# Graph stage: GpSimd negates a unit's row maxima ahead of the sigmoid pass, not behind it

### What is the reference?

```python
Xw = jnp.einsum('hnd,hde->hne', Xh, W)
f1 = jnp.einsum('hnd,hd->hn', Xw, V[:, 0, :, 0])
f2 = jnp.einsum('hnd,hd->hn', Xw, V[:, 1, :, 0])
sig = jax.nn.sigmoid(f1[:, :, None] + f2[:, None, :])
...
local_att = _masked_softmax(local_pattern[None] * sig, lmask)
long_att = _masked_softmax(long_range_pattern[None] * sig, gmask)
att = ALPHA * long_att + (1.0 - ALPHA) * local_att
Xa = jnp.einsum('hij,hjd->hid', att, Xw)
```

### What was edited?

In each unit of the stage but the first ones GpSimd's program had the sigmoid pass first and the negation behind it; now the negation comes first. Operations, buffers and semaphores are the same.

```diff
             def tile_d(i, m, last=False):
                 for h in range(H):
+                    negate_max(i, m, h)
                     if h < 2:
                         sigmoid(i, m, h + 2, True)
                     elif not last:
                         sigmoid(i + 1, m + 1, h - 2, True)
-                    negate_max(i, m, h)
 
...
             for h in range(2, H):
+                negate_max(0, 0, h)
                 sigmoid(1, 1, h - 2, True)
-                negate_max(0, 0, h)
```

### What did one profiled run look like?

The page is one execution under the profiler, slowest core; times in us unless marked ns, Lnnn a source line. Parts: engine busy times, 40 slices in busy tenths (PEclk is TensorE's granted clock), DMA queues, the critical chain, the costliest instruction groups (busy, mean ns, idle before and its releaser), DMA issues.

```text
span 745.2 us, 17855 instructions
## 1 busy us (share of the span) xinstructions
PE 686.9 (92%) x7096; PEld 613.2 (82%) x7096; DVE 564.6 (76%) x952; ACT 438.7 (59%) x570; POOL 232.8 (31%) x183
## 2 busy tenths in 40 slices
PE   8999999999999967999899999998999499999995
PEld 8878888888888856888788888887885499999995
DVE  4768888888888668999999999999986722333235
ACT  4733334334343688999999999999955211211122
POOL 1600000000100145658776878494810000000000
PEclk9999999999999986999999999999999799999998
DMA  7105453533534324787777777777729679999963
GB/s 225 59 20 206 161 179 113 188 150 129 208 113 169 113 85 183 294 320 302 315 299 310 298 285 303 311 291 283 311 96 420 245 282 426 426 426 428 427 296 113
DMA packets 30664, 182.75 MB, mean 245 GB/s; under 512 B 3600, under 2 KB 9104, under 8 KB 9104
## 3 DMA queue, kind: packets, MB, share of 16 engines
q1 hardware_dynamic: 30608, 181.95, 62.2%
HBM read 100.15 MB, written 81.79 MB: 244 GB/s over the span
## 4 chain that ended last, share of the span: by engine, by line
PE 45%; issue 24%; ACT 23%; DVE 5%; POOL 2%; POOLq 0%; DVEq 0%; ACTq 0%
PE banks L930 12%; ACT eb L692 9%; PE banks L903 8%; PE banks L1024 5%; ACT eb_more L692 4%; ACT eb L687 4%; PE banks L1037 4%; PE banks L912 4%; PE bank L903 3%; PE bank L1024 2%; ACT eb_more L687 2%; ACT att L700 2%; DVE eb L1414 1%; PE banks L944 1%; PE banks L885 1%
## 5 line engine op out<-in xcount | busy, mean ns | idle before, releaser
L1037 PE MATMUL banks<-att,xw 128*64 128x128 f32 x2048 | 126.7, 277 | 0.0
L1037 PEld LDWEIGHTS banks<-att,xw 128*64 128x64 f32 x2048 | 111.6, 138 | 10.5 <-issue 10.4
L1422 DVE COPY att<-banks 128x1536 f32<-128x1536 f32 x64 | 112.4, 1757 | 8.3 <-PE banks L1024 6.7
L1414 DVE CUSTOM_DVE_ANT_0 eb<-eb,adjt 128x2048 f32<-128x2048 f32 x43 | 101.9, 2369 | 2.2 <-POOL eb L519 2.2
L930 PE MATMUL banks<-vhl,att_hl 128*128 128x512 f32 (+1 forms) x512 | 101.9, 346 | 0.6 <-ACT att_hl L619 0.6
L519 POOL TENSOR_SCALAR eb<-eb 128x2048 f32<-128x2048 f32 x43 | 82.1, 1910 | 56.0 <-DVE hmax L1414 54.2
L619 ACT ACTIVATE att_hl<-banks 128x512 fp32r<-128x512 f32 x64 | 38.3, 600 | 97.3 <-PE banks L912 96.0
L692 ACT ACTIVATE eb<-eb,hneg 128x2048 f32<-128x2048 f32 x44 | 88.6, 2014 | 2.9 <-POOL hneg L524 2.9
L930 PEld LDWEIGHTS banks<-vhl,att_hl 128*128 128x128 f32 x512 | 80.5, 189 | 11.8 <-DVE x_sb L1315 0.8
L687 ACT ACTIVATE eb<-f2b,fnat 128x2048 f32<-128x2048 f32 x43 | 86.4, 2011 | 0.0
L524 POOL TENSOR_SCALAR hneg<-hmax 128x1 f32<-128x1 f32 x64 | 75.9, 1185 | 9.9 <-DVE hmax L1414 8.9
(11 more groups left out here) (180 smaller groups left out, 1153.7 us busy)
## 6 DMA issues: line engine op xcount, KB each, us to landing
att_dram<-att SPq DMA_DIRECT2D x60, 1024.0 KB, 4.6
ring<-att_dram SPq DMA_DIRECT2D x30, 2048.0 KB, 18.1
adjt<-in_adj SPq DMA_DIRECT2D x16, 1024.0 KB, 6.7
adjm_dram<-msk SPq DMA_DIRECT2D x16, 1024.0 KB, 4.8
adjt<-adjm_dram SPq DMA_DIRECT2D x16, 1024.0 KB, 6.8
x_sb<-in_x SPq DMA_DIRECT2D x4, 512.0 KB, 5.6
out<-ob SPq DMA_DIRECT2D x8, 256.0 KB, 2.2
wqkv<-in_wqT SPq DMA_DIRECT2D x1, 256.0 KB, 4.1
```

The lines of the kernel that those rows point to most:

```text
L1037: last = pe.matmul(bank[4 + KC * b + c][m * E:(m + 1) * E, 0:P], xw[:, j, h * E:(h + 1) * E], att[:, h, j * P:(j + 1) * P], start=(j == 0) ...
L1414: dve.tensor_tensor_reduce(slot(m, h), slot(m, h), adjt[:, b], 1.0, -3.0e38, ALU.mult, ALU.max, hmax[:, b, h:h + 1]).then_inc(hmax_ready, 1)
L1422: dve.tensor_copy(att[:, h, CH:4 * CH].rearrange("p (b n) -> p b n", b=3), banks123[:]).then_inc(attB, 1)
```

### What were the times without the change?

| | before |
|---|---|
| median of 3 runs | 747.22 us (745.67 to 747.74) |
| profiled execution | 747.0 us, span 745.2 us |
| busy over the span | PE 686.9, DVE 564.6, ACT 438.7, POOL 232.8 us |
| busy in the window 350 to 400 us, inside the graph stage | PE 45.27, DVE 48.95, ACT 50.00, POOL 38.37 us |
| granted TensorE clock in that window | 1.00 of full speed |

### What was expected?

ScalarE's 4.36 us beat bounds the graph stage, but VectorE's unit was to become 4.22 + d, about 4.44 with d = 0.2: 0.08 us times some 60 units is 5 us, less up to 1 us gain; 751.5 us, range 747.0 to 756.5.

### Faster or slower?

The edit hardly moved the run time (-0.24%).

The changed kernel takes 745.19 us in the median (744.02 to 745.41, 8 runs), the kernel before 746.93 us (745.67 to 747.74, 8 runs): ratio 0.9976, 95% interval 0.9966 to 0.9987. It is faster, by about 1.8 us. Run again later on another chip it took 744.80 us against 747.19, ratio 0.9964 (0.9949 to 0.9979).

The account below looks back on a forecast made before the run.

Parts of the forecast that it names:

- ScalarE sets the beat of 4.36 us: Graph stage: ScalarE, busy all 50.00 us of window 350 to 400, paces each unit (row tile and head) at 4.36 us.
- VectorE's maximum pass pays for what the sigmoid pass overlaps it, all but 0.15 us: Graph stage: GpSimd's sigmoid pass overlapping VectorE's masked-maximum pass lengthens the latter; of 0.47 us overlap 0.30 was lost.
- d: Graph stage: later start of GpSimd's sigmoid pass behind the negation, estimated at 0.15 to 0.3 us from the negation's 0.20.
- the sum of the prediction: VectorE's unit, readout to readout: 0.24 + 1.90 + d - 0.15, plus 2.23 from its pass's start to the readout.
- VectorE's unit becomes 4.22 us + d: Graph stage: VectorE's time per unit after the change, at least 4.22 + d; 4.42 with d = 0.2, against 4.36.
- about 0.02 more on the average for the statistics: VectorE's statistics step, in some units, raises the 4.42 us unit (d = 0.2) to about 4.44.
- A gain of up to 1 us from the exponential's waits: ScalarE's exponential waited 2.9 us over the kernel, mostly for negated maxima; up to 1 us gain set against the loss.
- The way named as the strongest to the other side: GpSimd starts the sigmoid pass while the negation drains, VectorE's slack absorbs the rest, 2.9 us of waits vanish: 745 us.

### Why was the prediction wrong?

The prediction was 751.5 us, range 747.0 to 756.5, slower; measured were 745.19 and later 744.80 us, faster by 0.24 to 0.36%.

*The main cause of the measured outcome* is ScalarE's wait in the fill of the graph stage, its first units from 273 to 306 us. In the kernel before, the exponential of unit 2 stood idle for 2.37 us until 285.97 us: its negated maxima came from a tiny GpSimd instruction that ran behind a 1.90 us sigmoid pass and so fell into VectorE's next maximum pass, which held it until its end (2.24 us for 128 values). Unit 6 waited 0.54 us in the same way (units are counted from 0). With the negation ahead, no exponential waits, and unit 2's starts at 283.46 us. With the negation ahead in the first eight units alone the kernel took 745.90 us, 1.3 less than the 747.24 us before. With units 2 and 3 alone ahead it took 745.96 us, 1.3 less. With the 56 later units ahead, and units 2 and 4 to 7 behind, it took 747.01 us, 0.2 less, an amount not told from none. With unit 2's single negation put back behind, all others ahead, it took 745.63 us against 744.80 for the full change, and the wait of 2.38 us was back. No loss is set against this gain, because the sigmoid pass was delayed by 0.08 us only and VectorE, at 4.354 us a unit on the average, stayed just under ScalarE's 4.361.

*Point by point:*

- ScalarE sets the beat of 4.36 us: right. After the change the exponentials stand 4.361 us apart, and ScalarE is busy 50.00 us of the window 350 to 400 us.
- VectorE's maximum pass pays for what the sigmoid pass overlaps it, all but 0.15 us: right. With the sigmoid pass pushed back by a second tiny operation they overlapped by 0.73 us (434.58 less 433.85) and the pass took 2.87 us, 0.59 longer than 2.28. The Trainium skill, "SBUF — State Buffer", section "Who interferes with whom", says that a VectorE instruction with two SBUF inputs and a GpSimd instruction that reads SBUF exclude each other, the loser blocking in full. The traces agree on who waits, in both directions: the negation that took 2.24 us, and the maximum pass of 2.87 us. Of the overlap, some 0.14 us cost nothing.
- The sigmoid pass starts later by d, 0.15 to 0.3 us: **this step failed, in size.** It took the negation's own length for the delay. Measured are 0.08 us (0.24 us from readout to sigmoid pass before, 0.32 after). The negation holds GpSimd 0.17 us from its start to the next start, but it begins 0.15 us after the readout, where the sigmoid pass, when it came first, began after 0.24. In the sum of the prediction, 0.24 + 1.90 + d - 0.15 + 2.23, it is d that was too large by 0.12 us a unit.
- VectorE's unit becomes 4.22 us + d, and about 0.02 more on the average for the statistics: right for the plain units, and this is what decided. With d = 0.08 it gives 4.30 us, and 4.29 was read. The average, 4.354 us, is 0.05 above the plain units and not 0.02, which is still under 4.361, so nothing is lost. By the formula the limit was d = 0.14 for a plain unit; by the average 0.007 us a unit were left, so an estimate from these figures puts it near d = 0.09. The forecast sat on its far side either way. With d raised to 0.25 by the second tiny operation the formula says 4.47; 4.46 was read in one unit, 4.49 over 36, and the kernel took 752.82 us, ratio 1.0076. The predicted slowdown is real for a delay 0.17 us longer.
- A gain of up to 1 us from the exponential's waits: the wrong size again. The page had 2.9 us of such waits, and they were named as the bound of the gain; they were then cut to 1 us with no row for it. The measured gain is 1.8 to 2.4 us. Not all of it is from those waits: about 0.3 us come from the steady units, where the prediction had no gain, and unit 2's wait gave 0.83 us in the medians.
- The way named as the strongest to the other side, a hidden delay, VectorE's slack and the 2.9 us of waits gone, at 745 us, came closest: half of the delay is hidden, the slack takes the rest, and the waits are gone. It had little of the chances.

*What stays open:* how the gain divides. Runs of the kernel before spread from 745.6 to 750.4 us, and at the low clock TensorE's transposes of the fill take 2.82 us instead of 1.47 to 1.53 for twelve. Unit 2's wait explains a third of the gain by the medians (0.83 of 2.39 us), and the later units about 0.3 us by the traces; unit 6's wait of 0.54 us came in two traces and not in a third whose negation was behind as well. The rest was not divided further. What unit 2's wait is worth goes by TensorE's clock: with the clock back at 286 and 287 us the traces with and without it differ by 2.04 us at unit 4, with the clock back at 291 and 292 us by 0.11 us. Five of the fifteen runs of the full change took 743.6 to 744.1 us, and the one of them that was traced had TensorE's clock back early. Of the 22 runs with only the first eight units or only units 2 and 3 ahead none was under 745.5 us; why is not known. Whether the earlier start of unit 2 also makes the clock return earlier was not tested.

### What carries over to other kernels?

A delay put in front of a long operation costs its start-to-start time less what the short one starts sooner, and only the part that passes the slack between the second busiest engine's unit and the bound's: here 0.08 us, which used up all but 0.007 of the slack. Write down that limit before choosing the size of the delay, and take it from the average over all kinds of units: the plain unit alone (4.30 against 4.36 us) makes it look roomier than it is. And read where an idle time lies, not only its sum: a wait of 2.4 us in the fill was worth 2.0 us two units on where nothing else held the stage up, and 0.1 us where the transposes at the low clock did. A tiny operation that releases the bounding engine should not be placed where another engine's long pass can lock it out.

### What did the runs show of the hardware?

- A GpSimd instruction on 128 x 1 values took 0.20 us alone and 2.24 to 2.35 us when it came while VectorE's two-input pass ran. The profile counts this as busy time: GpSimd's fell from 232.8 to 170.2 us with the same work.
- The lock also hits tiny VectorE instructions with two SBUF inputs. In the kernel with the second negation the 128 x 4 product of mask and reciprocal took 0.47 us, against 0.16 in the first and last row tile, and ended with the sigmoid pass (441.62 + 1.90 = 443.52 us), while the reciprocal in front of it, with one input, kept its 0.16 us:

```profile
441.62 1.90 POOL L520 TENSOR_SCALAR eb<-eb 128x2048 f32<-128x2048 f32 x1
...
442.79 0.16 DVE L1430 RECIPROCAL hrec<-hsum 128x4 f32<-128x4 f32 x1
443.06 0.47 DVE L1433 SCALAR_TENSOR_TENSOR hinv<-hmax,hrec 128x4 f32<-128x4 f32 x1
```

- TensorE was busy for 0.4 us only from 270 to 275 us, and its granted clock fell to 0.50. The moment at which it rose for good moved between 286 and 294 us over the profiled runs, also between two traces of one and the same kernel (292 and 287 us), and it moved unit 4 by 2.02 us there. The Trainium skill, "TensorE: Matmul & The Clock Gate", section "What's actually happening", says that the moment of such a change differs from run to run of one kernel; these traces agree.
